# Gated recurrence: two-stream scans, and two GpSimd passes in place of four

## The diff under test

GpSimd multiplies the candidate by the input gate as soon as the gates are there, and then by the inverted sum. VectorE adds EPS times the sum to the forget gate before it inverts the sum, so that the decay is the product of two arrays, and the two decay scans take both as streams with two multiplications a step. The inverted sums of one chunk and batch now lie one after the other in memory. The input gate's space takes the backward products, the candidate's the new information.

```diff
+        def gsum_at(batch, c):
+            return at + batch * (T // BATCH * ROW) + c * SEQ
+
         def gsum(b, c):
-            g = at + b * BLK // SEQ * (T // BATCH * ROW) + (b % (SEQ // BLK) * DC + c) * BLK
+            g = gsum_at(b * BLK // SEQ, c) + b % (SEQ // BLK) * BLK
             return W[:, g:g + BLK]
+
+        def gsum_whole(batch, c):
+            g = gsum_at(batch, c)
+            return W[:, g:g + SEQ]
...
             for n in range(1, NB * DC + 1):
...
+                pool.wait_ge(gates_done, n)
+                G.tensor_tensor(cand[:, c, t], cand[:, c, t], igate[:, c, t], ALU.mult).then_inc(scaled, 1)
+                pool.wait_ge(scaled, n)
                 pool.wait_ge(inv_ready, n)
-                G.tensor_tensor(fgate[:, c, t], fgate[:, c, t], gsum(b, c), ALU.mult).then_inc(rec_step, 1)
-                G.tensor_tensor(igate[:, c, t], igate[:, c, t], gsum(b, c), ALU.mult).then_inc(rec_step, 1)
-                pool.wait_ge(rec_step, 2 * n - 1)
-                G.tensor_scalar(fgate[:, c, t], fgate[:, c, t], EPS, 1.0, ALU.add, ALU.mult).then_inc(decay_ready, 1)
-                pool.wait_ge(rec_step, 2 * n)
-                G.tensor_tensor(igate[:, c, t], igate[:, c, t], cand[:, c, t], ALU.mult).then_inc(info_ready, 1)
+                G.tensor_tensor(cand[:, c, t], cand[:, c, t], gsum(b, c), ALU.mult).then_inc(info_ready, 1)
                 if 2 <= n <= 4:
                     shared_high(((0, 1), (2, 3), range(4, UNITS))[n - 2])
...
             def invert_sum(b, c):
+                t = slice(b * BLK, (b + 1) * BLK)
+                then(V.scalar_tensor_tensor(fgate[:, c, t], gsum(b, c), EPS, fgate[:, c, t], ALU.mult, ALU.add))
                 V.reciprocal(gsum(b, c), gsum(b, c)).then_inc(inv_ready, 1)
...
             def recur_first(bb, c):
-                dve.wait_ge(decay_ready, DC * (bb + 1) * (SEQ // BLK))
-                f = fgate[:, c, t]
-                V.tensor_tensor_scan(hT[:, c, t], f, f, cond[:, c, bb:bb + 1], ALU.mult, ALU.bypass)
+                dve.wait_ge(inv_ready, DC * (bb + 1) * (SEQ // BLK))
+                V.tensor_tensor_scan(hT[:, c, t], fgate[:, c, t], gsum_whole(bb, c), cond[:, c, bb:bb + 1], ALU.mult,
+                                     ALU.mult)
...
             def recur_rest(bb, c, pool_adds=False):
-                f = fgate[:, c, t]
+                suffix = igate[:, c, t]
                 dve.wait_ge(info_ready, DC * (bb + 1) * (SEQ // BLK))
-                suffix = cand[:, c, t]
-                then(V.tensor_tensor_scan(suffix[:, ::-1], f[:, ::-1], f[:, ::-1], 1.0, ALU.mult, ALU.bypass))
-                i = igate[:, c, t]
+                then(V.tensor_tensor_scan(suffix[:, ::-1], fgate[:, c, t][:, ::-1], gsum_whole(bb, c)[:, ::-1], 1.0,
+                                          ALU.mult, ALU.mult))
+                i = cand[:, c, t]
                 then(V.tensor_tensor(i, i, suffix, ALU.mult))
                 ins = V.tensor_tensor_scan(suffix, i, i, 0.0, ALU.add, ALU.bypass)
```

More of the change, by code:

```diff
@@ L293, in adaln_ffn_moe @@
         inv_ready = sem("inv_ready")
-        rec_step = sem("rec_step")
+        scaled = sem("scaled")
         info_ready = sem("info_ready")
         terms_ready = sem("terms_ready")
-        decay_ready = sem("decay_ready")
         hid_ready = sem("hid_ready")
@@ L552, in _ @@
                     pool.wait_ge(terms_ready, 1)
-                    G.tensor_tensor(hT[:, 0, SEQ:2 * SEQ], hT[:, 0, SEQ:2 * SEQ], cand[:, 0, SEQ:2 * SEQ], ALU.add)\
+                    G.tensor_tensor(hT[:, 0, SEQ:2 * SEQ], hT[:, 0, SEQ:2 * SEQ], igate[:, 0, SEQ:2 * SEQ], ALU.add)\
                         .then_inc(hid_ready, 1)
```

## The computation

```python
forget_gate = sigmoid(einsum('bsd,hd->bsh', x, W_f) + b_f)
input_gate = sigmoid(einsum('bsd,hd->bsh', x, W_i) + b_i)
gate_sum = forget_gate + input_gate + EPS          # EPS = 1e-8
forget_norm = forget_gate / gate_sum
input_norm = input_gate / gate_sum
candidate = einsum('bsd,hd->bsh', x, W_h) + b_h
new_info = input_norm * candidate
log_cumprod = cumsum(log(forget_norm + EPS), axis=1)
scaling = exp(log_cumprod[:, -1:] - padded[:, :-1])  # product of the decays from here to the end
hidden = cumsum(scaling * new_info, axis=1) + exp(log_cumprod) * initial_hidden
```

## Where the time went without the edit

| | |
|---|---|
| time, median of 3 (lowest to highest) | 714.4 us (713.11 to 715.41) |
| the profiled execution: its own time, its span | 715.92 us, 714.1 us |
| TensorE (PE) busy, share of the span | 568.9 us, 80% |
| VectorE (DVE) busy | 520.9 us, 73% |
| ScalarE (ACT) busy | 302.5 us, 42% |
| GpSimd (POOL) busy | 221.5 us, 31% |
| mean granted TensorE clock, share of full speed | 0.928 |
| L915 inversions, 128x512 | x8, 3350 ns each |
| L527 GpSimd products, 128x512 | x8, 1488 ns each |

### One profiled run, no edit

The page is one execution under the profiler, slowest core; times in us unless marked ns, Lnnn a source line. Parts: engine busy times, 40 slices in busy tenths (PEclk is TensorE's granted clock), DMA queues, the critical chain, the costliest instruction groups (busy, mean ns, idle before and its releaser), DMA issues. The chain is left out here.

```text
span 714.1 us, 11273 instructions
## 1 busy us (share of the span) xinstructions
PE 568.9 (80%) x3068; PEld 323.7 (45%) x3069; DVE 520.9 (73%) x990; ACT 302.5 (42%) x474; POOL 221.5 (31%) x232
## 2 busy tenths in 40 slices
PE   5696989927876578777629889898888988889994
PEld 2342434416443255444305545454554545546662
DVE  1898988698687986788626778777877777874430
ACT  1688934421433225333404444444434445345541
POOL 2060003941246601166752122222222222222222
PEclk9899899975999859999959999999999999999997
DMA  8970013100234434489657989797864555557563
GB/s 286 370 271 0 1 58 153 45 29 16 42 71 63 65 65 112 101 207 209 162 107 130 174 173 176 167 186 165 173 135 81 89 85 85 85 85 122 100 106 51
DMA packets 167510, 85.71 MB, mean 120 GB/s; under 512 B 147344, under 2 KB 161424, under 8 KB 166832
## 3 DMA queue, kind: packets, MB, share of 16 engines
q1 hardware_dynamic: 157952, 73.63, 44.3%
q0 software_dynamic: 9520, 11.61, 10.9%
HBM read 32.07 MB, written 18.89 MB: 71 GB/s over the span
## 5 line engine op out<-in xcount | busy, mean ns | idle before, releaser
L1295 PE MATMUL ps<-weight_slots,xT 128*128 (+1 forms) x1320 | 283.6, 371 | 50.0 <-DMA xT<-moved_rows 19.5
L1295 PEld LDWEIGHTS ps<-weight_slots,xT 128*128 128x128 f16 x1320 | 130.1, 99 | 189.6 <-issue 56.2
L543 POOL DMA_INDIRECT out_rows<-yb,idx x55 | 94.0, 1708 | 299.6 <-ACT yb L687 211.5
L1319 PE MATMUL ps<-weight_slots,h_T 128*128 (+1 forms) x1155 | 140.9, 279 | 39.4 <-ACT yb L687 39.4
L1319 PEld LDWEIGHTS ps<-weight_slots,h_T 128*128 128x128 f16 x1155 | 112.1, 99 | 74.3 <-issue 54.0
L669 ACT ACTIVATE work<-work 128x938 f32<-128x938 f32 x55 | 54.2, 986 | 208.0 <-DVE work L1080 208.0
L1104 DVE SCALAR_TENSOR_TENSOR hs<-work,h_inv,hs 128x938 f16<-128x938 f32 x55 | 65.9, 1198 | 74.2 <-ACT hs L680 74.2
L677 ACT ACTIVATE hs<-work,h_inv 128x938 f16<-128x938 f32 x55 | 59.3, 1077 | 80.6 <-DVE h_inv L1087 63.0
L1080 DVE TENSOR_TENSOR work<-work,ps 128x938 f32<-128x938 f32 x55 | 61.8, 1124 | 28.4 <-PE ps L1295 23.0
L865 DVE SCALAR_TENSOR_TENSOR weight_slots<-weight_slots,wscale (+2 forms) x63 | 65.4, 1040 | 11.0 <-POOL weight_slots L520 4.3
L664 ACT ACTIVATE work<-ps,gup_inv 128x938 f32<-128x938 f32 x55 | 56.8, 1032 | 15.6 <-PE ps L1295 15.6
(11 more groups left out here) (181 smaller groups left out, 566.9 us busy)
## 6 DMA issues: line engine op xcount, KB each, us to landing
weight_slots<-in_experts SPq DMA_DIRECT2D x24, 725.0 KB, 5.8
weight_slots<-in_experts SPq DMA_DIRECT2D x3, 2900.0 KB, 10.2
moved_rows<-weight_slots SPq DMA_DIRECT2D x1, 5070.0 KB, 30.2
weight_slots<-in_x_t SPq DMA_DIRECT2D x4, 512.0 KB, 7.9
out_rows<-work SPq DMA_DIRECT2D x16, 128.0 KB, 1.8
h_T<-hs SPq DMA_TRANSPOSE x110, 3.1
weight_slots<-in_w_in_t SPq DMA_DIRECT2D x1, 1024.0 KB, 10.9
weight_slots<-in_w_out SPq DMA_DIRECT2D x1, 1024.0 KB, 11.2
```

The source lines that it names most:

```text
L543: G.indirect_dma_start(out, bass.IndirectOffsetOnAxis(ap=idx[:, u:u + 1], axis=0), yb[:, u, :], None, compute_op=ALU.add).then_inc(added, 16)
L1295: ins = M(bank(base + b, 0, HALF), xT[:, par, part * DC + c, :], Wh[:, bass.ds(at + (a + low * I + b * HALF), HALF)], start=(c == 0 and pa ...
L1319: M(bank(6, 0, D), h_T[:, par, c if part else IC + c, :], Wh[:, bass.ds(at + (a + low * DU), D)], start=(c == 0 and part == 0 and low == 0 ...
```

## A guess before measuring

VectorE was taken to set the pace where the change acts; 3.10 + 3.33 + 1.82 + 1.07 + 1.12 + 1.11 = 11.6 us off and 5.5 us on, about 6 us net, gave 707.8 us, range 703.5 to 711.3.

## On the chip

Change in run time: +1.0%.

The change made the kernel slower: 722.21 us (median of four, 721.56 to 723.67) against 714.7 us, ratio 1.0101 with a 95% interval of 1.0083 to 1.0119. 707.8 us had been forecast.

What follows compares the result with a forecast made beforehand.

Steps and rivals of the forecast that it cites:

- What VectorE saves in the first batch should reach the end: First batch: VectorE sets the pace, TensorE waits 15.3 us for its last addition, so savings there should shorten the whole kernel.
- the eight new passes: Added VectorE work over 128x512, one pass a block, four in shared tiles 0 to 3: 8 x 0.69 = 5.5 us.
- The strongest way to the other side: Each added VectorE pass meets GpSimd and takes 1.76 us, 14.1 us against 11.6, ending at 716.9 us; slower: chance 0.04.
- The local sum: Waits and stretched VectorE instructions give 11.6 us off, added passes 5.5 us on, about 6 us net, nearly all first batch.
- two waits for GpSimd: First batch: VectorE's waits of 3.10 us before the first scan and 3.33 us for the weight halves should go.
- a sum of gates: A VectorE instruction stretched beside GpSimd, 1.76 us against 0.69 us, should give back about 1.07 us.
- the first scan: First batch: VectorE's scan, stretched beside GpSimd to 3.47 us against 2.35 us, should give back about 1.12 us.
- The second batch "about even": Second batch: savings and added VectorE passes roughly cancel, so nearly all the net gain falls in the first batch.
- 1.82 + 1.11: Second batch's first scan: its 1.82 us wait goes, and its stretch, 3.46 us against 2.35 us, gives back about 1.11 us.
- "No loss" in scans with two working operators: Decay scans: two working operators, 0.42 us for 128 elements in the trace, run no slower per element than with a bypass.

## Review

### Why the prediction was wrong

**The main cause.** VectorE's work for the tiles of the routed experts is a loop of 358 instructions that runs three times, ten tiles a round. The change does not touch it, but puts eight instructions ahead of it, and at its new place each jump back to its start stops VectorE until instructions are fetched: 7.20 us idle ahead of the first product of tile 26, which begins the second round, and 5.17 us ahead of that of tile 36, which begins the third. The trace puts both down to "issue", to no semaphore. From tile 25 to 26 it now takes 15.58 us (8.92 before), from 35 to 36 13.55 us (8.86), together 11.35 us more. That is what turned a gain of some 5 us into a loss of 7.5 us. Eight memsets put ahead of the loop in the old kernel, in time that VectorE spends waiting, cost 10.3 us alone (725.34 against 715.04 us); the whole change with eight VectorE instructions taken out ahead of the loop took 709.53 us, with 120 idle ones added 710.02 us, with 248 710.75 us, where the change as it stands took 722.21 us and the kernel before 714.7 to 715.04 us.

**What is shown of the mechanism, and what is inferred.** Each stopping kernel has 28 packets in the instruction queue of 8 KB packets, the others 18 to 20. In the kernel after, VectorE's branch back is at 458.32 us and the loop's first instruction at 464.96 us, 6.64 us later, where the kernel before needs 0.33 us; two packets start in between and a third 0.6 us behind it, while the transfers of weights and transposed rows keep the queues busy (DMA share 0.85 from 458 to 466 us). The trace does not name the engine that a packet is for. But in the six stops of the three stopping kernels VectorE goes on 1.3 to 1.5 us after a packet has ended, and 128 and 257 more VectorE instructions bring one and two packets more (19 and 20 against 18). So these packets are taken for VectorE's, with 128 instructions in 8 KB.

Which places hold the loop can be worked out from these traces. With 96 idle instructions added to the change, which put the loop 104 later than in the kernel before (723.7 us), VectorE ran one instruction after the jump and stopped again for the next packet, so a block ends right behind the loop's first instruction. In that kernel's second and third rounds a packet also starts when VectorE is 132 and 258 instructions into the loop, so a block has about 128. In the kernel before the loop then begins at the 24th instruction of a block and ends at the 381st of the 384 of three blocks. Put 128 later it lies the same, 257 later it ends at the 382nd, and neither stops. Eight later it ends at the 389th, and 104 later, from the 128th, at the 485th: both touch a fourth block, and both stop. This was worked out after the runs, and none was made to test it. The stops alone would also fit blocks of 256 of which two are held (the loop from the 152nd to the 509th of 512 in the kernel before, past the 512th in each stopping kernel); only the packets speak for 128.

The Trainium skill ("Runtime: NRT & Kernel Launch", section "Instruction fetch mechanics") says that an engine holds two blocks of its program, fetched in sequence, and that a taken branch to a block no longer held waits for a fetch. The stops agree with that. The page's blocks are 16 KiB, 256 instructions, while the packets at the stops have 8 KB.

**"What VectorE saves in the first batch should reach the end": the step that failed.** The saving reached every tile up to the 25th and was then lost at a place far from the change. The forecast had taken the path from the first batch to the end as free of loss, and priced the eight new passes by their duration, 0.69 us each, and not as eight instructions ahead of a loop: the stops at its two jumps, 11.35 us, stood in no term. The strongest way to the other side had been seen in the new passes meeting GpSimd (14.1 us in all); they took 0.89 us on average, 7.1 us in all, and did not decide it.

**The local sum: right, a little too large.** 11.6 us off and 5.5 us on, 6 us net, had been forecast. Without the stops the medians show 4.3 to 5.5 us (the largest with a fraction of a microsecond from eight copies left out). In the first batch the time from the first sum of gates to the last addition fell from 52.4 us (110.73 to 163.13) to 47.8 us (108.86 to 156.61), 4.65 us, where 3.10 + 3.33 + 1.07 + 1.12 - 2.76 = 5.9 us had been expected: two waits for GpSimd, a sum of gates and the first scan shorter, less four new passes. Two terms were mis-sized. The four new passes of this batch took 0.69, 0.69, 1.64 and 1.34 us, 4.4 us and not 2.8; GpSimd worked beside the last two. And the first scan stayed stretched, at 3.36 us against 3.47 us; its 1.12 us did not come back. In both kernels a GpSimd product lay beside its start (L532 from 141.69 for 1.28 us before, L538 from 134.44 for 2.00 us after), while the scan at 147.01 us, which met only a weight half (from 147.19 for 4.76 us), took 2.34 us. That the product is what stretches it is argued from these rows and not tested alone. Part of the loss was made up by a gain that no term held: the waits for ScalarE's gates fell from 2.33 to 0.88 us.

**The second batch "about even": nearly right.** By VectorE's first product of each tile the kernel after is 5.92 us ahead of the kernel before at tile 0 and 2.84 us at tile 4, so tiles 0 to 3 lost 3.1 us together, forecast 2.8 for four new passes; the step to tile 5 won 2.96 us (15.40 to 12.44 us), forecast 1.82 + 1.11. A further 1.4 us, in no term, came at tile 6.

**"No loss" in scans with two working operators: right.** The forward scan of 1024 elements with two multiplications took 2.34 us where nothing met it, the one with a multiplication and a bypass 2.35 us.

**GpSimd still blocks VectorE.** The sums of gates in tiles 1 to 3 took 1.72 us before and after, since GpSimd's product for the next block now stands where another pass stood. The Trainium skill ("SBUF — State Buffer", section "SBUF: two separate sides") says that a VectorE operation with two inputs in SBUF and a GpSimd operation that reads it share a pair of ports, which the one that starts first holds for its whole instruction. The trace agrees: GpSimd's product L535 runs from 187.68 for 1.27 us, and the sum that starts at 187.78 takes 1.72 us, 0.68 us where GpSimd rests.

### What to carry to other kernels

An edit ahead of a loop moves the loop, and a few idle instructions more or less can cost more than the edit brings: here eight cost 10.3 us, where the edit brings 4.3 to 5.5 us. After any change, compare the first tile of each later round with the kernel before and look for idle time put down to "issue" and for more instruction packets; if they are there, move the loop by merging small instructions or by adding some where the engine waits anyway, and only then judge the change. How far to move it, try: eight back and 120 or 249 on cured it here, 96 on did not. A gain is followed to the end tile by tile: the lead over the kernel before shows at once where it is lost.

### What was not expected of the hardware

Eight instructions of a few tens of nanoseconds, in idle time, slowed a 715 us kernel by 1.5%, and 248 of them left the whole change at its gain. A stop at the loop's jump took from 5.17 to 7.81 us in these runs, where a whole round of ten tiles takes 86 us (465.62 to 551.77 us in the kernel before).
